# Six idle products ahead of the feed-forward units, and a new order of every engine's program, in a quantized attention and feed-forward layer

## The edit

The lists of steps of all five engines are reordered, and six products whose result nobody reads (`fill.6`, each 128 x 256 in bf16, into a bank that is free) are put between `y.turn` and `unit.0`. Some steps move to other places by much: `load_own` goes ahead of `load.O@0`, `load_gate.0` and `load_gate.2` go back, and `load_up.2` goes ahead of the last attention loads. POOL's list has `split_hi.1` and `split_lo.1` among groups 5 and 6, and `split_hi.0` and `split_lo.0` at its end. The Sqrt table of ScalarE (ACT) is loaded behind `z_hi.3`. `norm_o` becomes a function that several engines could call, and `add_v` and `V_SPLIT` are new, but the set is empty and no list calls them elsewhere than before.

```diff
 SP_STEPS = """
-load_scales load_x.0 load_x.1 load_x.2 load_x.3 load.KV@0 load.Q@0 load_mask load.Q@1 load.KV@1 load_rope load.O@0
-load.KV@2 load.Q@3 load.Q@2 load.KV@3 load_gate.1 load_gate.2 load.Q@5 load.Q@4 load.KV@4 load_own load.O@1 load.O@2
-load_gate.0 load.KV@5 load.Q@6 load.O@3 load.KV@6 load_up.0 load.Q@7 load.O@5 load.KV@7 load_gate.3 load.O@4 load.O@6
-load_up.3 load_up.1 load.O@7 load_wide load_up.2 load_down store"""
+load_x.0 load_scales load_x.1 load_x.2 load_x.3 load.KV@0 load.Q@0 load.KV@1 load.Q@1 load_rope load_mask load.Q@2
+load.KV@2 load.KV@3 load.Q@3 load_own load.O@0 load_gate.1 load.Q@4 load.KV@5 load.KV@4 load.O@1 load.Q@5 load.O@2
+load.Q@6 load.KV@6 load.O@3 load_up.3 load.KV@7 load_up.0 load.Q@7 load_up.1 load.O@4 load_gate.0 load_gate.3 load.O@5
+load_up.2 load.O@6 load_gate.2 load.O@7 load_wide load_down store"""
 POOL_STEPS = """
...
-add_pairs@2 convert.KV@3 cosine@2 sine@2 rope_sum@2 convert.KV@4 convert.Q@4 add_pairs@3 cosine@3 sine@3 rope_sum@3
-split_hi.0 convert.KV@5 convert.Q@5 add_pairs@4 convert.O@2 cosine@4 sine@4 convert.KV@6 rope_sum@4 convert.Q@6
-add_pairs@5 convert.O@3 cosine@5 sine@5 rope_sum@5 split_hi.1 convert.Q@7 add_pairs@6 convert.KV@7 cosine@6 sine@6
-rope_sum@6 convert.O@4 convert.O@5 add_pairs@7 cosine@7 sine@7 convert.O@6 rope_sum@7 convert.O@7 set_mean widen
-split_lo.0 split_lo.1"""
...
+convert.KV@5 convert.Q@5 convert.O@2 add_pairs@4 convert.Q@6 cosine@4 sine@4 convert.KV@6 rope_sum@4 convert.O@3
+add_pairs@5 split_hi.1 cosine@5 sine@5 rope_sum@5 convert.Q@7 convert.O@4 add_pairs@6 convert.KV@7 cosine@6 sine@6
+rope_sum@6 split_lo.1 convert.O@5 add_pairs@7 cosine@7 sine@7 rope_sum@7 convert.O@6 convert.O@7 widen set_mean
+split_hi.0 split_lo.0"""
 ACT_STEPS = """
...
-copy_pt.0@6 scaled.V0@7 exp.3@6 out_hi.1@5 copy_pt.1@6 copy_pt.2@6 copy_pt.3@6 split_hi.2 exp.0@7 copy_v@7 copy_pt.0@7
-exp.1@7 exp.2@7 out_hi.1@6 copy_pt.1@7 copy_pt.2@7 exp.3@7 copy_pt.3@7 out_hi.0@7 out_hi.1@7 split_hi.3 table.Sqrt
-z_hi.0 z_hi.1 y.keep z_hi.2 z_hi.3 split_hi.5 split_hi.6 split_hi.4 y.root split_hi.7 table.Silu silu.0 split_hi.8
...
+copy_pt.0@7 out_hi.1@6 copy_pt.1@7 exp.2@7 exp.3@7 copy_pt.2@7 copy_pt.3@7 split_hi.3 out_hi.0@7 out_hi.1@7 split_hi.4
+split_hi.5 z_hi.0 y.keep z_hi.1 z_hi.2 z_hi.3 table.Sqrt split_hi.6 y.root table.Silu silu.0 silu.1 h_hi.0 split_hi.9
...
 DVE_STEPS = """
...
-center.0 center.1 center.2 z_lo.0 center.3 z_lo.1 z_lo.2 y.stats z_lo.3 split_lo.3 y.var split_lo.5 split_lo.4 y.rstd
...
+center.0 center.1 center.2 z_lo.0 z_lo.1 center.3 z_lo.2 z_lo.3 y.stats split_lo.3 y.var y.rstd split_lo.4 gated.0
...
 PE_STEPS = """
...
-turn_o.1@7 out.3@6 out.0@7 out.1@7 out.2@7 out.3@7 y.mean y.turn unit.0 unit.1 unit.2 unit.3 turn_h.0 unit.4 unit.5
...
+values.1@7 out.1@6 turn_o.0@7 turn_o.1@7 out.2@6 out.3@6 out.0@7 out.1@7 out.2@7 out.3@7 y.mean y.turn fill.6 unit.0
...
+            def fill(times):
+                both = ident[:].bitcast(BF16)
                 for _ in range(times):
-                    nc.tensor.matmul(dst[:], ident[:].bitcast(BF16)[:, 0:P], mask[:].bitcast(BF16)[:, 0:S], start=True,
-                                     stop=True)
...
+                    nc.tensor.matmul(pt_bank[1][:, 0:2 * P], both[:, 0:P], both, start=True, stop=True)
```

More of the change, by code:

```diff
@@ L53, with on_act @@
 PROJECTIONS = [(g, w) for g in range(NKV) for w in (K, Q, V)]
-ON_ACT = {K: (0,), Q: (0, 2), V: (0,)}
+V_SPLIT = ()
+def on_act(g, w):
+    return (0, 2) if w == Q or (w == V and g in V_SPLIT) else (0,)
 PRODUCTS = [(g, w, kb) for g, w in PROJECTIONS for kb in range(KB)]
 PLACE = {p: i for i, p in enumerate(PRODUCTS)}
-BY_ACT = [kb in ON_ACT[w] for g, w, kb in PRODUCTS]
+BY_ACT = [kb in on_act(g, w) for g, w, kb in PRODUCTS]
 FIRST_PRODUCTS = 4 * KB
@@ L88 @@
[L88 to L92, removed]
@@ L98 @@
-z_hi.0 z_hi.1 y.keep z_hi.2 z_hi.3 split_hi.5 split_hi.6 split_hi.4 y.root split_hi.7 table.Silu silu.0 split_hi.8
-h_hi.0 silu.1 split_hi.9 silu.2 split_hi.10 h_hi.1 silu.3 split_hi.11 h_hi.2 h_hi.3"""
-DVE_STEPS = """
-scale.V look.0 moment.0 scale.K scale.Q variance.0 look.1 moment.1 variance.1 look.2 inverse.0 inverse.1 moment.2
-norm_x.0 variance.2 norm_x.1 inverse.2 look.3 moment.3 variance.3 inverse.3 norm_x.3 xt_lo.0 xt_lo.1 xt_lo.2 xt_lo.3
-paired.K1@0 paired.K2@0 paired.K3@0 paired.Q1@0 paired.Q3@0 paired.V1@0 add_pairs@0 paired.V2@0 paired.V3@0
@@ L104 @@
[L104 to L118, removed]
@@ L119 @@
-center.0 center.1 center.2 z_lo.0 center.3 z_lo.1 z_lo.2 y.stats z_lo.3 split_lo.3 y.var split_lo.5 split_lo.4 y.rstd
-gated.0 split_lo.7 split_lo.6 h_lo.0 gated.1 gated.2 split_lo.8 h_lo.1 split_lo.9 split_lo.10 gated.3 h_lo.2 h_lo.3
-split_lo.11 result"""
+norm_x.2 convert.Q@0 set_mask convert.KV@1 convert.Q@1 sine@0 add_pairs@1 convert.KV@2 convert.Q@2 convert.KV@3 sine@1
+add_pairs@2 convert.Q@3 cosine@2 sine@2 rope_sum@2 convert.Q@4 add_pairs@3 convert.KV@4 cosine@3 sine@3 rope_sum@3
+convert.KV@5 convert.Q@5 convert.O@2 add_pairs@4 convert.Q@6 cosine@4 sine@4 convert.KV@6 rope_sum@4 convert.O@3
@@ new lines @@
+add_pairs@5 split_hi.1 cosine@5 sine@5 rope_sum@5 convert.Q@7 convert.O@4 add_pairs@6 convert.KV@7 cosine@6 sine@6
+rope_sum@6 split_lo.1 convert.O@5 add_pairs@7 cosine@7 sine@7 rope_sum@7 convert.O@6 convert.O@7 widen set_mean
+split_hi.0 split_lo.0"""
+ACT_STEPS = """
+root.0 root.1 xt_hi.0 root.2 root.3 convert.KV@0 xt_hi.1 xt_hi.2 xt_hi.3 scaled.K0@0 scaled.Q0@0 scaled.Q2@0
+scaled.V0@0 scaled.K0@1 swap@0 scaled.Q0@1 scaled.Q2@1 table.Exp scaled.V0@1 exp.0@0 copy_v@0 exp.1@0 scaled.K0@2
+copy_pt.0@0 swap@1 scaled.Q0@2 exp.2@0 copy_pt.1@0 scaled.Q2@2 exp.3@0 copy_pt.2@0 scaled.V0@2 copy_pt.3@0 convert.O@0
@@ new lines @@
+swap@2 exp.0@1 scaled.K0@3 out_hi.1@0 exp.1@1 copy_v@1 copy_pt.0@1 exp.2@1 scaled.Q0@3 copy_pt.1@1 exp.3@1 scaled.Q2@3
+copy_pt.2@1 copy_pt.3@1 scaled.V0@3 swap@3 convert.O@1 scaled.K0@4 exp.0@2 exp.1@2 out_hi.1@1 exp.2@2 copy_v@2
+copy_pt.0@2 scaled.Q0@4 copy_pt.1@2 copy_pt.2@2 exp.3@2 scaled.Q2@4 exp.0@3 scaled.V0@4 copy_pt.3@2 swap@4 copy_v@3
+scaled.K0@5 exp.1@3 exp.2@3 copy_pt.0@3 scaled.Q0@5 exp.3@3 scaled.Q2@5 copy_pt.1@3 out_hi.1@2 copy_pt.2@3 scaled.V0@5
+exp.0@4 copy_pt.3@3 scaled.K0@6 swap@5 exp.1@4 exp.2@4 exp.3@4 copy_v@4 scaled.Q0@6 copy_pt.0@4 out_hi.1@3 copy_pt.1@4
@@ new lines @@
+scaled.Q2@6 copy_pt.2@4 exp.0@5 copy_pt.3@4 scaled.V0@6 swap@6 scaled.K0@7 copy_v@5 exp.1@5 copy_pt.0@5 exp.2@5
+exp.3@5 out_hi.1@4 scaled.Q0@7 exp.0@6 copy_pt.1@5 copy_pt.2@5 scaled.Q2@7 copy_pt.3@5 scaled.V0@7 exp.1@6 exp.2@6
+copy_v@6 swap@7 copy_pt.0@6 copy_pt.1@6 exp.3@6 out_hi.1@5 copy_pt.2@6 copy_pt.3@6 split_hi.2 exp.0@7 copy_v@7 exp.1@7
+copy_pt.0@7 out_hi.1@6 copy_pt.1@7 exp.2@7 exp.3@7 copy_pt.2@7 copy_pt.3@7 split_hi.3 out_hi.0@7 out_hi.1@7 split_hi.4
+split_hi.5 z_hi.0 y.keep z_hi.1 z_hi.2 z_hi.3 table.Sqrt split_hi.6 y.root table.Silu silu.0 silu.1 h_hi.0 split_hi.9
@@ new lines @@
+split_hi.7 h_hi.1 split_hi.8 split_hi.10 silu.2 split_hi.11 h_hi.2 silu.3 h_hi.3"""
+DVE_STEPS = """
+look.0 moment.0 variance.0 scale.Q look.1 inverse.0 norm_x.0 moment.1 look.2 variance.1 moment.2 look.3 inverse.1
+variance.2 norm_x.1 moment.3 inverse.2 scale.K variance.3 xt_lo.0 inverse.3 norm_x.3 scale.V xt_lo.1 xt_lo.2 xt_lo.3
+paired.K1@0 paired.K2@0 paired.K3@0 paired.Q1@0 paired.Q3@0 paired.V1@0 paired.V2@0 add_pairs@0 paired.V3@0
+paired.K1@1 cosine@0 paired.K2@1 paired.K3@1 paired.Q1@1 rope_sum@0 paired.Q3@1 masked.0@0 masked.1@0 paired.V1@1
@@ new lines @@
+paired.V2@1 paired.V3@1 masked.2@0 paired.K1@2 paired.K2@2 paired.K3@2 masked.3@0 paired.Q1@2 cosine@1 paired.Q3@2
+rope_sum@1 recip.1@0 paired.V1@2 paired.V2@2 norm_o.1@0 masked.0@1 paired.V3@2 masked.1@1 paired.K1@3 paired.K2@3
+masked.2@1 paired.K3@3 out_lo.1@0 masked.3@1 paired.Q1@3 add_out.0@0 paired.Q3@3 masked.0@2 paired.V1@3 masked.1@2
+add_out.1@0 recip.1@1 masked.2@2 paired.V2@3 paired.V3@3 norm_o.1@1 add_out.2@0 paired.K1@4 paired.K2@4 add_out.3@0
+paired.K3@4 masked.3@2 out_lo.1@1 paired.Q1@4 masked.0@3 add_out.0@1 paired.Q3@4 paired.V1@4 paired.V2@4 masked.1@3
@@ new lines @@
+recip.1@2 add_out.1@1 masked.2@3 paired.V3@4 add_out.2@1 paired.K1@5 paired.K2@5 norm_o.1@2 paired.K3@5 masked.3@3
+paired.Q1@5 add_out.3@1 paired.Q3@5 recip.1@3 out_lo.1@2 masked.0@4 paired.V1@5 paired.V2@5 add_out.0@2 paired.V3@5
+masked.1@4 add_out.1@2 paired.K1@6 masked.2@4 paired.K2@6 masked.3@4 add_out.2@2 norm_o.1@3 paired.K3@6 add_out.3@2
+paired.Q1@6 masked.0@5 out_lo.1@3 paired.Q3@6 add_out.0@3 masked.1@5 paired.V1@6 paired.V2@6 add_out.1@3 recip.1@4
+paired.V3@6 masked.2@5 norm_o.1@4 add_out.2@3 paired.K1@7 masked.3@5 paired.K2@7 paired.K3@7 out_lo.1@4 recip.1@5
@@ new lines @@
+masked.0@6 add_out.3@3 paired.Q1@7 add_out.0@4 paired.Q3@7 masked.1@6 masked.2@6 norm_o.1@5 add_out.1@4 masked.3@6
+add_out.2@4 paired.V1@7 add_out.3@4 out_lo.1@5 paired.V2@7 paired.V3@7 recip.1@6 add_out.0@5 norm_o.1@6 masked.0@7
```

(58 more changed lines are left out.)

31 lines of the change are left out of this document (removed).

## The computation

```python
def _dequant(codes, scales):
    return (codes.astype(jnp.float32) - 8.0) * jnp.repeat(scales, 128, axis=0)
# attention: x is (2, 512, 512); 32 query heads, 8 key/value heads of 128
xn = _layernorm(x)
q, k, v = xn @ _dequant(q_codes, ...), xn @ _dequant(k_codes, ...), xn @ _dequant(v_codes, ...)
q, k = _rope(q), _rope(k)
attn = softmax(q @ k.T * HD ** -0.5 + causal_mask)
x = x + (attn @ v) @ _dequant(o_codes, o_scales)
# feed-forward, on a layernorm and then an RMS norm
n = _layernorm(x); nx = n * rsqrt(mean(n * n) + 1e-5) * ln_w
x = x + (silu(nx @ gate_w.T) * (nx @ up_w.T)) @ down_w.T
```

## The kernel as it stood

| | |
|---|---|
| time, median of 3 runs | 183.95 us (182.83 to 184.46) |
| the profiled execution's own time | 181.97 us |
| its span, slowest core (core 6) | 180.0 us |
| spans of cores 0 to 7 | 178.9, 179.4, 178.7, 174.9, 179.9, 174.5, 180.0, 174.1 us |
| granted TensorE clock, cores 6 and 7 | 0.979, 1.000 |
| busy: PE, DVE, ACT, POOL | 86%, 83%, 66%, 62% |
| POOL busy from 60 to 120 us (core 6) | 57.3 of 60 us |
| PE busy from 60 to 120 us (core 6) | 59.6 of 60 us |
| DMA share from 60 to 80, 80 to 100, 100 to 120, 120 to 140 us (core 6) | 0.92, 0.50, 0.32, 1.01 |

### Profiler output for the unedited kernel

How to read it: one execution, slowest core, us unless ns; L and a number is a source line. 1 busy time by engine, 2 the same in 40 slices (tenths; PEclk the granted TensorE clock), 3 DMA queues, 4 the chain that set the end, 5 groups by cost and what they waited for, 6 DMA issues and landing times.

```text
span 179.9 us, 3646 instructions; the slowest of 8 cores (174.1 to 180.0 us)
## 1 busy us (share of the span) xinstructions
...
## 2 busy tenths in 40 slices
...
GB/s 159 221 290 330 334 311 341 341 291 175 257 293 321 320 329 352 333 148 2 4 249 309 148 0 0 221 258 291 335 367 310 327 4 0 0 0 0 0 0 58
DMA packets 6209, 36.10 MB, mean 201 GB/s; under 512 B 688, under 2 KB 944, under 8 KB 2992
## 3 DMA queue, kind: packets, MB, share of 16 engines
...
...
## 4 chain that ended last, share of the span: by engine, by line
PE 37%; DMA 22%; POOL 20%; issue 9%; DVE 4%; SPq 3%; ACT 3%; POOLq 0%; DVEq 0%; ACTq 0%
DMA codes_in<-qkv_codes 15%; DMA yt<-x_own 7%; PE bank L1058 6%; PE bank L1059 6%; PE bank L1060 6%; POOL codes L421 5%; POOL swapped L442 5%; PE bank L991 4%; POOL roped L447 3%; PE bank L951 3%; PE bank L1017 3%; POOL acc L428 3%; PE bank L1034 2%; PE bank L941 2%; PE bank L970 2%
## 5 line engine op out<-in xcount | busy, mean ns | idle before, releaser
L768 DVE SCALAR_TENSOR_TENSOR yt<-bank,scales_sb,yt 128x128 f32<-128x128 f32 x112 | 31.0, 342 | 3.3 <-DMA yt<-x_own 2.4
L421 POOL TENSOR_SCALAR codes<-codes_in 128x2048 f16<-128x2048 int32 (+1 forms) x15 | 22.5, 1499 | 12.4 <-DMA codes_in<-qkv_codes 11.6
L721 DVE SCALAR_TENSOR_TENSOR acc<-bank,scales_sb,acc 128x512 f32<-128x512 f32 x32 | 23.9, 748 | 2.0 <-PE bank L941 0.6
L941 PE MATMUL bank<-xt_hi,codes 128*128 128x512 f16 x60 | 22.9, 381 | 2.2 <-DVE pair L706 0.9
L621 ACT ACTIVATE probs<-probs,lowest 128x128 f32<-128x128 f32 (+3 forms) x32 | 18.1, 569 | 9.0 <-DVE lowest L731 9.0
L951 PE MATMUL bank<-roped 128*128 128x128 f32 (+3 forms) x64 | 22.5, 444 | 1.0 <-DVE roped L447 0.8
L941 PE MATMUL bank<-xt_lo,codes 128*128 128x512 f16 x60 | 22.7, 379 | 0.0
L442 POOL TENSOR_TENSOR swapped<-swapped,rope_sb 128x1024 f32<-128x1024 f32 x8 | 18.9, 2367 | 3.3 <-ACT swapped L615 3.2
L603 ACT ACTIVATE part<-bank,scales_sb 128x128 f32<-128x128 f32 x64 | 18.2, 377 | 3.8 <-PE bank L937 3.5
L937 PE MATMUL bank<-xt_hi,codes 128*128 128x128 f16 x128 | 17.5, 220 | 3.4 <-ACT part L603 1.5
L991 PE MATMUL bank<-v_sb,pt 128*128 128x128 f32 x160 | 19.7, 277 | 0.7 <-ACT pt L454 0.6
(11 more groups left out here) (128 smaller groups left out, 396.1 us busy)
## 6 DMA issues: line engine op xcount, KB each, us to landing
...
```

What stands on the lines that cost most here:

```text
L421: last = ops.tensor_scalar(dst, src, -8.0, 1.0, ALU.add, ALU.mult)
L721: last = nc.vector.scalar_tensor_tensor(out=dst, in0=src[:], scalar=by, in1=so_far, op0=ALU.mult, op1=ALU.add)
L768: nc.vector.scalar_tensor_tensor(out=yt[:, nb], in0=out_bank(nn)[:, nb * OWN:(nb + 1) * OWN], scalar=o_sc[:, nb, nn:nn + 1], in1=yt[:, nb] ...
L941: last = nc.tensor.matmul(dst[:], wk[:, kb], xx[:, kb], start=xx is xt_hi, stop=xx is xt_lo)
```

## Forecast, written ahead of the run

It took the slowest cores to lose time waiting for x_own and in the norm, with POOL and TensorE nearly always busy from 60 to 120 us. -2.7 - 1.7 - 1.6 + 2 = -4.0 us, from 183.95 to about 179.9 us (176.5 to 183.3).

## On the chip

Run time went up by 0.73%.

| | before | after |
|---|---|---|
| time, median of 21 runs each | 182.88 us (181.65 to 184.46) | 184.22 us (183.77 to 184.79) |
| ratio, 95% interval | 1 | 1.0073 (1.0049 to 1.0096) |
| the profiled execution's own time | 181.97 us | 183.91 us |
| its span, slowest core | 180.0 us (core 6) | 182.0 us (core 7) |
| mean granted clock, cores 0 to 7 | 0.990, 0.988, 1.000, 0.997, 0.991, 1.000, 0.979, 1.000 | 0.989, 0.988, 0.934, 0.934, 0.989, 0.981, 0.944, 0.951 |

The change made the kernel 0.7% slower. None of its 21 runs is under 183.77 us.

A forecast was written before the change was run, and what follows sets the result against it.

The forecast's parts named there:

- the half-speed stretch: After TensorE's long idle time in the norm, eight products start 0.43 us apart instead of 0.23 us; removing this saves 1.6 us.
- case for the slower side: POOL's 2.6 us come whole, other loads land late, gate_lo is late and the clock falls: about 186 us; slower by over 1%: 0.07.
- The load of x_own earlier: On core 2 DVE, then POOL wait for x_own, landing at 54.95 us; issuing its load several loads earlier saves 2.7 us.
- The norm: VectorE's first nxt_lo is slow beside POOL's up_lo, idling TensorE 2.54 us against 0.86; saves 1.7 us, plus 1.6 us of half-speed products.
- POOL's up_lo in the attention: POOL takes 4.5 us of up_lo into the attention, gives up 1.9 us of split_hi.0, delaying the last rope_sum: 2 us counted.

## Looking back

### Why the prediction was wrong

The prediction said 179.9 us, within 176.5 to 183.3 us, and faster by over 1% with a chance of 0.78. Measured were 184.22 us, against 182.88 us before, a ratio of 1.0073 (1.0049 to 1.0096): the kernel is slower, by less than 1%, to which the prediction gave 0.15. The 183.95 us from which it counted was 1.1 us above the median of 21 runs; that isn't what failed.

**The main cause.** TensorE's granted clock falls to 0.81 on most pairs of cores at about 136 us and stays there to the end, so that the feed-forward products start 0.26 us apart instead of 0.23 us. In the profiled execution this costs 4.4 us from the mean of y to the end (41.02 us on core 7 at 0.81, 36.65 us on core 0 at full clock, with the same program). Part of the price lies ahead of the mean of y. Over 21 executions the cores with a mean clock under 0.96, called fallen here, have a median span of 181.8 us and the others 176.4 us, and each execution had fallen cores. With the idle products taken out of the changed kernel, one execution of four had no fallen core; it took 179.45 us, against 182.99 us for the kernel before on that chip, and the three others took 184.1 to 184.6 us. It is a single execution.

**The step that failed** is one that the prediction took without a word: that the feed-forward part runs at full clock once the half-speed stretch is gone. It counted the clock only as the price of an idle time (8 products at half clock), and had no term for a clock that falls while TensorE is busy. Its case for the slower side was also another one (POOL's 2.6 us, late loads, half clock in spite of all), so the time lies on the other side for a reason that it didn't name.

**The terms of the sum, one by one.**

- The load of x_own earlier, -2.7 us: mis-sized. Moved alone in the kernel before, the load brought 181.80 us against 182.15 us, a ratio of 0.9978 (0.9939 to 1.0016). The prediction read the wait on core 2 (2.3 us) as that of all slow cores. Core 6, the slowest, waited only 0.4 us for x_own; it was 2.5 us behind core 7 one step earlier (43.19 against 40.72 us), which this load doesn't touch. In the changed kernel the latest core reaches the step behind x_own at 56.77 us, against 57.50 us before: -0.7 us.
- The norm, -1.7 us for the wait of VectorE behind POOL and -1.6 us for half-speed products, together -3.3 us: right in mechanism and in size. On the four cores at full clock the part from the mean of y to the end took 36.5 to 36.7 us, against 39.83 us on core 6 before: -3.2 us. With POOL's up_lo alone moved in the kernel before, VectorE's first nxt_lo took 0.35 us in place of 2.04 us, and this part took 36.6 to 37.9 us on all eight cores. Filling the idle time in the kernel before with 20 more products, and nothing else, made it 0.7% faster (ratio 0.9934, 0.9906 to 0.9963).
- POOL's up_lo in the attention, +2 us: right in sign, its size isn't shown. From one add_pairs to the next around it POOL took 16.3 us, against 14.1 us before. But these 2.2 us are the 4.54 us of up_lo less one conversion of o_codes (2.0 us) that the new list does earlier, and the new list also has one conversion less ahead of the last rope_sum. The latest core began that rope_sum at 122.79 us, against 122.18 us before: +0.6 us. So the first and this term together, forecast at -0.7 us, came to +0.7 us at the mean of y (140.85 us on core 0 at full clock, against 140.17 us on core 6 before).

These rows of POOL's timeline (start us, us, engine, line, operation) show the stretch around up_lo, first the kernel before, core 6, then the changed kernel, core 7:

```profile
99.70 1.27 POOL L428 TENSOR_TENSOR acc<-pair 128x512 f32<-128x512 f32 x1 [0.33 <-DVE pair L706]
...
109.48 4.04 POOL L413 TENSOR_SCALAR o_codes_sb<-codes_in,o_up 128x2048 bf16<-128x2048 int32 x2
113.78 1.28 POOL L428 TENSOR_TENSOR acc<-pair 128x512 f32<-128x512 f32 x1 [0.26 <-DVE pair L706]
...
99.17 1.27 POOL L437 TENSOR_TENSOR acc<-pair 128x512 f32<-128x512 f32 x1
...
108.79 4.54 POOL L504 TENSOR_TENSOR up_lo<-up,w_hi_early 128x2048 fp32r<-128x2048 f32 x1
113.43 1.97 POOL L422 TENSOR_SCALAR o_codes_sb<-codes_in,o_up 128x2048 bf16<-128x2048 int32 x1
115.48 1.28 POOL L437 TENSOR_TENSOR acc<-pair 128x512 f32<-128x512 f32 x1
```

In total: 180.0 us of span before, +0.8 us in the attention, -3.2 us behind it and +4.4 us for the clock make 182.0 us. Without the fall the span would have been about 177.5 us (core 0, the slowest at full clock), 1.4% less than before. By an estimate from this span (the changed kernel's time was 1.9 us over its span) the time would have been about 179.4 us. It would have been near the forecast partly by luck, since the attention ended later and not earlier, as the forecast has it.

**What brings the fall** stays open; the runs narrow it down.

- It isn't the idle products: it began at about the same time without them, some 6 us ahead of where they stand. It isn't the early load of x_own: with it late all 20 pairs of cores fell, and the kernel before didn't fall with it early (0 of 40 pairs). It isn't the hole in the loads as a whole (from 128 to 130 us the eight cores together load at 16 GB/s, before at 2605 GB/s): with one load moved back and the hole partly filled 16 of 24 pairs fell, though about 5 us later.
- The new order of the compute lists isn't needed for a fall: the kernel before with its idle time filled went to 0.81 on three of four pairs, for 3 to 15 us. It isn't enough either: the new compute lists with the old order of the loads fell in 1 of 16 pairs. TensorE stalled there for 3.6 to 6.6 us, but the stall was over at 62.3 us, and the end of the attention was as dense as in the changed kernel, at a clock of 1.00.
- Idle time right ahead of the place may keep it off: with the old end of TensorE's list TensorE stood idle for 3.9 of 5 us at 129 to 134 us, and 0 of 16 pairs fell, but that kernel takes 3.1% more.
- A rival that no run tests is how near in time the two cores of a pair work. In the changed kernel the cores of fallen pairs ended 0.5 us apart in the mean and the others 1.5 us; in the kernel before they ended 4.9 us apart (13 executions) and in the new lists with the old loads 4.7 us. The two runs that were to change this distance, with x_own late and with x_own early, hardly did (0.8 and 4.3 us apart). Nearness alone isn't enough: six pairs of the kernel before ended 0.5 to 1.0 us apart and didn't fall.

Why the fall lasts in the changed kernel, and was over within 3 to 15 us in the kernel before with its idle time filled, stays open, too: from 145 us on both have TensorE fully busy with the same kinds of products. That the chip limits current is what the Trainium skill says of such a clock (page "TensorE: Matmul & The Clock Gate", section "Seeing it yourself": a limiter at 13/16); the 0.81 in the rows agrees, but no run here measured current.
